# The attention's last twelve steps: third-group magnitudes on ScalarE, their triangle on POOL, heads in the weighing's bank

## The chip, the cores and the metric

The program runs on one core of a Trainium2 chip. The metric is the device time of one execution in microseconds. Three runs of the kernel before took 408.25, 408.61 and 410.2 us, the median is 408.61 us.

## The reference: what is computed

Tokens are 4 batches of 512 rows with 128 channels. Three layers follow each other, each with a residual:

```python
x = x + 0.5 * ffn(layernorm(x))      # top-1 of 8 experts, 128 -> 512 -> 128
x = x + attention(layernorm(x))
x = x + 0.5 * ffn(layernorm(x))
```

The attention has 16 heads of 8 channels and two score matrices per head, over a causal mask:

```python
L   = q @ k.T  * scale;   L_y = q @ k_y.T * scale
agg = sum(exp(clip(L_y, -15, 15)) * mask, axis=-1) + EPS
r   = log(abs(L) + EPS) - log(agg + EPS)
w   = softplus(r) * mask
out = (w / (sum(w, axis=-1) + EPS)) @ v
```

softplus(log(a) - log(b)) is log(1 + a/b), so the kernel scales q by 1/agg, forms the scores a second time, takes their absolute value, and takes log(1 + that). These are the weights of the values.

## The kernel before

Every engine has its own instruction list, written out by hand; what orders them against each other is semaphores. The attention is one loop over steps (`for s in range(END_STEP)`, 50 steps) that each engine's list follows. One step deals with two heads (a head pair), 8 steps make a batch. In step s the kernel forms the first scores of pair s ("A", for agg) and, 12 steps later (`LAG`), the second scores of pair v = s - 12 ("B", for the weights). So steps 0 to 11 have only A, 12 to 31 have both, 32 to 43 (v = 20 to 31, "the last twelve steps") have only B, and 44 to 49 are the tail, into which the second FFN's routing is already woven.

The B scores of a pair, by tiles of 128 keys, come in three groups: g = 0 (keys tile 0, 2 x 512 columns), g = 1 (tiles 3 and 1, 2 x 512) and g = 2 (tile 2, 2 x 256). TensorE writes each group into one of three PSUM slots of two banks (`scores_b`, L1807), when the group before it in that slot has been read (`slot_free`). VectorE reads it with a bitwise AND against a mask (`abs_scores`, L1412): it clears the sign and, in the tiles on the diagonal, everything above it. ScalarE takes log(1 + w) in two parts (`logs`, L1039): part 0 is group 0, part 1 is groups 1 and 2 together. In steps 12 to 31 ScalarE itself reads group 2 (`magnitudes`, L1060, an Abs), without a mask, and POOL clears the part above the diagonal after the logarithm (`lower_triangle`, L817); in the last twelve steps VectorE does all three groups.

Two pairs (four heads) are weighed together by TensorE (`weigh`, L1829, four pieces): in an even step pieces 0 and 1, in the odd step after it pieces 2 and 3; the fourth piece (keys tile 2) is the one that needs the triangle. ScalarE copies the sums out of bank 6 (`av_out`, L1078), TensorE turns them (`weighed_t`, L1843), VectorE copies the turned heads out (`heads_out`, L1432). In the last steps the turned heads go to a bank of the slot that group 2 uses (`ao_bank`, `HEADS_IN`), so the next pair's first piece waits only for ScalarE's copy (`s_aot`).

Per batch other work is put between: agg_sums, scale_q (L729) and TensorE's transpose of the scaled queries (L1886) in steps 32 and 33 for batch 3; then the queries are split in three bf16 terms (VectorE L1454 rounds, L1457 forms the remainder, POOL L778 and L780 the other two terms) and SP stores them by 8 DMAs that TensorE waits for in step 36. POOL then computes a short series (`query_part`, L735 to L743): for batches 1 and 2 (`MIDDLE`) one part in each of four steps, for batch 3 all four parts in step 33. When a batch's last heads are out, POOL normalises them (L793 to L796), TensorE turns and projects them (L1899, L1905), and VectorE adds the residual (L1505).

POOL's list in one step of the loop begins so:

```python
for s in range(END_STEP):
    if 0 < s - LAG <= STEPS - LAG:
        lower_triangle(s - LAG - 1)
    ...                       # agg sums, scaled q, terms, series, normalising
```

Of the kernel before, what the change touches and what calls it, by code (L numbers as in the profile page):

```python
# [95 lines left out]
TURN_AT = ((NB - 1) * HP + Q_AT + 8, (NB - 1) * HP + Q_AT + 9, STEPS + LAG - 1, (NB - 1) * HP + X_AT)  # L96

MIDDLE = (1, 2)
ROUTE_TILES = ((0, 8), (8, 16)), ((0, 8), (8, 16))
SCORE_BANKS, RANK_BANKS, INDEX_BANK, COEF_BANK = ((2, 3), (3, 2)), ((4, 5), (5, 4)), 2, 3  # L100

# [38 lines left out]

def by_act(v, g):

    return v + LAG < STEPS and g == 2


def dve_reads(n):
# [14 lines left out]
def slot(n):  # L161

    return n % 2 if n < 3 * TWO_SLOTS else (n + 2) % 3


def ao_fill(v):

    return b_fill(v, 2) if v < STEPS else fills_before(v + LAG)


def ao_shared(v):

    return v + 3 + LAG >= STEPS


def ao_bank(v):

    return 2 * slot(ao_fill(v + 3)) if ao_shared(v) else AV_BANK


HEADS_IN = {ao_fill(v + 3): v + 2 for v in range(0, STEPS, 2) if ao_shared(v)}


def build(nc, x_in, wattn_in, wg_in, w1_in, w2_in, b2_in, out):
# [4 lines left out]
    with ctx:  # L189
# [363 lines left out]
        def _(pool):  # L553
# [283 lines left out]
                    third_term(m)  # L837

            for s in range(END_STEP):
                if 0 < s - LAG <= STEPS - LAG:  # L840
                    lower_triangle(s - LAG - 1)
                for b in range(NB):
                    at = s - b * HP
                    if at == (R_AT if b else A_AT):
                        agg_sums(b)
                    if at == R_AT and not LAG <= s < STEPS:
                        scale_q(b)
                    if at == Q_AT + (b in MIDDLE):
                        scaled_q_terms(b)
                    if at == (C_AT - 4 if b else C_AT - 5):  # L850
                        value_sums(b)
                    if at == V_AT:
                        key_counts(b)
                    if at == N_AT and s >= STEPS:
                        normalise(b)
                terms(s)
                for b in range(NB):
                    at = s - b * HP
                    if b in MIDDLE:
                        if at in (Q_AT + 2, Q_AT + 3, Q_AT + 4, Q_AT + 6):  # L860
                            query_part(b, min(at - Q_AT - 2, QUERY_PARTS - 1))
                    elif at == Q_AT:
                        for part in range(QUERY_PARTS):
                            query_part(b, part)
                if LAG <= s < STEPS:
                    for g in DIRECT:
                        clip_and_mask(s, g)
                    for b in range(NB):
                        at = s - b * HP
                        if at == R_AT:  # L870
                            scale_q(b)
                        if at == N_AT:
                            normalise(b)
# [8 lines left out]
        def _(act):  # L882
# [150 lines left out]
            def logs(v, part):  # L1033

                act.wait_ge(s_read, dve_reads(b_fill(v, (0, 2)[part])))
                if part == 1 and by_act(v, 2):
                    act.wait_ge(s_mag, v + 1)
                w = weights(v)[:, :, (0, SEQ)[part]:(SEQ, HEAD_W)[part]]
                act.activation(w, w, ACT.Ln, bias=1.0, scale=1.0).then_inc(s_ln, 1)  # L1039
# [40 lines left out]
            for s in range(END_STEP):  # L1080
                v = s - LAG
                if LAG <= s < STEPS:
                    for b in MIDDLE:
                        if s - b * HP == Q_AT + 1:
                            scaled_q(b)
                    if leaving(v) is not None:
                        av_out(leaving(v))
                    if v:
                        logs(v - 1, 1)
                    logs(v, 0)  # L1090
                    if s > LAG:
                        late(s - 1)
                    direct_exponentials(s, 1)
                    exponentials(s, 0)
                    magnitudes(v)
                    direct_exponentials(s, 2)
                else:
                    if s > STEPS and leaving(v) is not None:
                        av_out(leaving(v))
                    if 1 <= v <= STEPS:  # L1100
                        logs(v - 1, 1)
                    if 0 <= v < STEPS:
                        logs(v, 0)
                if s < LAG:
                    for g in range(3):
                        exponentials(s, g)
                after(s)
                for b in range(2):
                    if s == TURN_AT[b]:
                        copy_xnt(2, b, b + 1, XNT1)  # L1110
                if s == TURN_AT[2] + 1:
                    copy_xnt(2, 2, 3, XNT1)
                if s == LN_EARLY:
                    deviations(4)
                if s == LN_EARLY + 1:
                    normal_rows(0, 6, 3)
# [8 lines left out]
        def _(dve):  # L1125
# [299 lines left out]
            def heads_out(v):  # L1425

                dve.wait_ge(s_aotp, v // 2 + 1)
                w = 2 * (HD + 1)
                bank = ao_bank(v)
                for par in range(2):  # L1430
                    at = v % HP * (HD + 1) + par * HP * (HD + 1)
                    dve.tensor_copy(  # L1432
                        AO.rearrange("p i h c -> p i (h c)")[:, :, at:at + w],
                        PS[:, bank, AO_COL:AO_COL + TB * 2 * w].rearrange("p (i r) -> p i r", i=TB)
                        [:, :, par * w:(par + 1) * w]).then_inc(s_ao, 1)

            def v_prefix(b):
# [9 lines left out]

            def scaled_q_terms(b):

                if b not in MIDDLE:  # L1450
                    dve.wait_ge(s_qt, b + 1)
                    if b:
                        dve.wait_ge(s_qps, STACK_DMAS * b)
                    dve.tensor_copy(QP3[:, 0, :], PS[:, 7, :]).then_inc(s_qhi, 1)  # L1454

                dve.wait_ge(s_qhi, b + 1)
                dve.tensor_tensor(QREM, PS[:, 7, :], QP3[:, 0, :], ALU.subtract).then_inc(s_qrem, 1)  # L1457
# [92 lines left out]
            for s in range(END_STEP):  # L1550
                v = s - LAG
                if v == 1:

                    dve.wait_ge(s_lo, 12)
                if LAG <= s < STEPS:
                    full_step(s)
                    continue
                if s == STEPS:
                    direct_sums(s - 1, 1)
                    direct_sums(s - 1, 2)  # L1560
                for g in range(3):
                    if 0 <= v < STEPS:
                        abs_scores(v, g)
                    if g == 2 and leaving(v) is not None:
                        heads_out(leaving(v))
                    if s < STEPS:
                        clip_scores(s, g)
                    between(s, g)
                after(s)
                if s == LN_EARLY - 1:  # L1570
                    variance(4)
                if s == LN_EARLY:
                    inverse(4)
                    route_scores(1, 0)
# [10 lines left out]
        def _(pe):  # L1585
# [182 lines left out]
            def slot_free(n):  # L1768
# [4 lines left out]
                elif n >= 2:  # L1773
# [5 lines left out]
                        pe.wait_ge(s_mag, of + 1)  # L1779
                    else:  # L1780
                        pe.wait_ge(s_read, dve_reads(before))
                    if n - 3 in HEADS_IN:

                        pe.wait_ge(s_ao, HEADS_IN[n - 3])

            def scores_a(s, g):
                b, hp, n = s // HP, s % HP, a_fill(s, g)
# [26 lines left out]
            def weigh(v, piece):  # L1814

                j = WEIGH_TILES[piece]
                pe.wait_ge(s_ln, 2 * v + (3 if piece == 0 else 4))
                if j == 2 and by_act(v, 2):
                    pe.wait_ge(s_low, v + 2)
                if piece == 0 and v and ao_shared(v - 2):  # L1820
                    pe.wait_ge(s_aot, v // 2)
                elif piece == 0 and v:
                    pe.wait_ge(s_ao, v)
                b = v // HP
                for u in (v, v + 1):
# [9 lines left out]
            def weighed_t(v):  # L1835

                pe.wait_ge(s_aot, v // 2 + 1)
                if ao_shared(v):
                    slot_free(ao_fill(v + 3))
                used = ident[:, :].rearrange("p (q r) -> p q r", r=QUAD)[:, :, 0:HD + 1]  # L1840
                for i in range(TB):
                    at = AO_COL + i * 4 * (HD + 1)
                    last = pe.matmul(PS[:, ao_bank(v), at:at + 4 * (HD + 1)],  # L1843
                                     AOT[:, i * P:(i + 1) * P], used, start=True, stop=True)
                last.then_inc(s_aotp, 1)

# [63 lines left out]
            for s in range(END_STEP):  # L1910
# [64 lines left out]

                if s == LN_EARLY - 1:
                    pe.wait_ge(s_read, dve_reads(fills_before(END_STEP) - 1))
                    gate(1, 0, 0, 2)
                if s == LN_EARLY:
                    gate(1, 0, 2, 8)  # L1980

                    idle_products(6)
                if s == LN_EARLY + 1:

                    idle_products(3)
                if s == LN_EARLY + 2:

                    ranks(1, 0)
# [50 lines left out]
```

## Time and profile before

| | us |
|---|---|
| median of three runs | 408.61 |
| the profiled execution | 409.16 |
| its span, from the first to the last instruction | 407.3 |
| TensorE busy in the span | 326.3 |
| VectorE busy | 295.5 |
| ScalarE busy | 289.1 |
| POOL busy | 209.0 |

The profile calls the engines PE (TensorE), DVE (VectorE), ACT (ScalarE), POOL (GpSimd) and SP (the queue that issues DMAs). A row of the timeline gives the start, the length of the piece, the engine, the line, the operation with its shapes, how many instructions are merged, and in square brackets how long the engine stood idle before it and who released it. On ScalarE and VectorE the next instruction starts up to 0.1 us before the one ahead has ended, so starts tell more than sums of lengths. PEclk is the granted TensorE clock: 1.00 is 2.4 GHz and 0.50 is 1.2 GHz.

### The profile page before, as it was taken

Reading aid. Unit: us, or ns where it says so; the run is one execution under the profiler, and the core shown is the slowest. Engines: PE = TensorE matmul, PEld = TensorE weight load, DVE = VectorE, ACT = ScalarE, POOL = GpSimd, SP = SyncE. Lnnn points to the kernel's source line nnn. Section 1 sums busy time; section 2 is a strip of 40 time slices with the busy share of each in tenths; the row PEclk is TensorE's granted clock in tenths of the full one; section 3 lists DMA queues with packets and bytes.
Section 4 is the critical chain, followed back from the end, with each engine's and each line's share of the span. In section 5 each row is a group of like instructions: output and inputs, shape, how many; then the busy total and the mean of one; then the engine's idle time right before and its main releaser. Section 6 shows DMA issues by size and latency. Waiting matters only on the chain.

```text
span 407.3 us, 8267 instructions
## 1 busy us (share of the span) xinstructions
PE 326.3 (80%) x2412; PEld 194.3 (48%) x2412; DVE 295.5 (73%) x628; ACT 289.1 (71%) x686; POOL 209.0 (51%) x348
## 2 busy tenths in 40 slices
PE   6879999995776545778877688788878998899992
PEld 6639999642243211213323223242334454499992
DVE  5664443288879988999998989989998747644431
ACT  2915556324989999999998989995667658255561
POOL 6575645300335475677776766784540014765542
PEclk9989999996589955868968958888999899899997
DMA  8786755134478989003000030000300086577640
GB/s 250 262 239 187 215 167 164 45 105 137 130 203 219 227 206 211 0 2 85 22 1 2 0 105 1 2 0 3 103 2 2 0 253 214 170 210 209 167 133 28
DMA packets 37993, 47.61 MB, mean 117 GB/s; under 512 B 4288, under 2 KB 26816, under 8 KB 37696
## 3 DMA queue, kind: packets, MB, share of 16 engines
q1 hardware_dynamic: 33616, 36.20, 33.1%
q0 software_dynamic: 2560, 6.30, 5.3%
q10 hardware_dynamic: 1776, 4.60, 3.4%
q8 instruction: 21, 0.34, 0.4%
q14 instruction: 20, 0.16, 0.1%
HBM read 24.02 MB, written 6.29 MB: 74 GB/s over the span
## 4 chain that ended last, share of the span: by engine, by line
PE 42%; DVE 21%; ACT 15%; issue 7%; DMA 6%; POOL 4%; SPq 2%; ACTq 1%; POOLq 0%; DVEq 0%
PE PS L1673 11%; PE PS L1683 10%; PE PS L1829 6%; DVE R L1412 6%; ACT R L1039 4%; ACT R L1029 4%; ACT CL L1029 4%; DVE CL L1397 3%; PE PS L1807 3%; PE PS L1607 3%; DVE agg L1421 2%; DMA R<-rows_d,R 2%; SPq L507 2%; ACT R L1049 2%; PE PS L1792 2%
## 5 line engine op out<-in xcount | busy, mean ns | idle before, releaser
L1412 DVE TENSOR_TENSOR R<-PS,MB 128x1024 int32<-128x1024 int32 (+1 forms) x76 | 84.6, 1132 | 12.3 <-PE PS L1807 11.7
L1039 ACT ACTIVATE R<-R 128x1024 f32<-128x1024 f32 x64 | 78.6, 1273 | 9.3 <-DVE R L1412 9.3
L916 ACT ACTIVATE R<-PS,R 128x128 f32<-128x128 f32 x184 | 52.6, 368 | 40.7 <-PE PS L1673 40.7
L1792 PE MATMUL PS<-R 64*128 64x512 bf16 (+3 forms) x256 | 40.2, 368 | 29.1 <-DVE CL L1397 15.7
L1829 PE MATMUL PS<-R,V 128*32 128x256 f32 (+3 forms) x512 | 56.0, 540 | 4.0 <-ACT R L1039 4.0
L1807 PE MATMUL PS<-QPS,R 64*128 64x512 bf16 (+3 forms) x256 | 38.0, 347 | 22.7 <-DVE CL L1397 18.1
L1673 PE MATMUL PS<-R 128*128 (+1 forms) x368 | 51.2, 282 | 1.4 <-DVE R L1278 0.9
L1683 PE MATMUL PS<-R 128*128 (+1 forms) x368 | 48.8, 276 | 0.7 <-ACT R L916 0.7
L1673 PEld LDWEIGHTS PS<-R 128*128 128x128 f32 x368 | 44.6, 191 | 4.2 <-issue 1.5
L1683 PEld LDWEIGHTS PS<-R 128*128 128x128 f32 x368 | 44.7, 192 | 1.1 <-ACT R L916 1.1
L1397 DVE SCALAR_TENSOR_TENSOR CL<-PS,MA 128x1024 f32<-128x1024 f32 x32 | 38.9, 1215 | 6.8 <-PE PS L1792 6.4
L1792 PEld LDWEIGHTS PS<-R 64*128 64x128 bf16 x256 | 11.5, 100 | 65.4 <-DVE CL L1397 21.3
L803 POOL TENSOR_SCALAR R<-R 128x1024 f32<-128x1024 f32 (+1 forms) x40 | 33.0, 826 | 18.7 <-ACT R L1049 17.8
L1029 ACT ACTIVATE CL<-CL 128x512 f32<-128x512 f32 x64 | 39.9, 633 | 3.6 <-DVE CL L1397 3.5
L1421 DVE TENSOR_REDUCE agg<-R 128x2 f32<-128x768 f32 (+2 forms) x60 | 38.9, 679 | 3.1 <-POOL R L810 3.0
L674 POOL DMA_INDIRECT R<-rows_d,R x32 | 31.7, 990 | 17.2 <-PE PS L1673 6.0
L1807 PEld LDWEIGHTS PS<-QPS,R 64*128 64x128 bf16 x256 | 10.9, 99 | 61.5 <-DVE CL L1397 35.6
L1297 DVE SCALAR_TENSOR_TENSOR R<-R,scoef (+1 forms) x46 | 16.3, 354 | 27.9 <-DVE R L1303 26.1
L1049 ACT ACTIVATE R<-PS 128x1024 f32<-128x1024 f32 (+1 forms) x40 | 32.7, 818 | 2.0 <-PE PS L1792 1.2
L1303 DVE SCALAR_TENSOR_TENSOR R<-PS,scoef,R 128x128 f32 (+1 forms) x46 | 16.1, 351 | 23.7 <-PE PS L1683 23.5
L1631 PE MATMUL PS<-onesb 128*128 128x512 bf16 x120 | 31.5, 419 | 0.0
L1029 ACT ACTIVATE R<-R 128x384 f32<-128x384 f32 (+2 forms) x72 | 28.9, 411 | 0.0
(189 smaller groups left out, 554.4 us busy)
## 6 DMA issues: line engine op xcount, KB each, us to landing
R<-w SPq DMA_DIRECT2D x38, 258.0 KB, 3.6
R<-R SPq DMA_DIRECT2D x32, 128.0 KB, 2.4
R<-R SPq DMA_DIRECT2D x16, 256.0 KB, 6.3
QPS<-R SPq DMA_DIRECT2D x32, 128.0 KB, 2.4
R<-w ACTq DMA_DIRECT2D x8, 258.0 KB, 4.3
rows_d<-X SPq DMA_DIRECT2D x8, 256.0 KB, 4.2
R<-w ACTq DMA_DIRECT2D x1, 2048.0 KB, 8.8
rows_d<-R SPq DMA_DIRECT2D x8, 256.0 KB, 2.5
```

The lines of the kernel that those rows point to most:

```text
L916: last = act.activation(HT[:, k % 2, c * P:(c + 1) * P], PS[:, k % 2, c * P:(c + 1) * P], ACT.Gelu, bias=W1[:, k, F + c:F + c + 1])
L1029: act.activation(e, e, ACT.Exp, scale=SCALE, accum_out=aggf[:, ds(s + (2 * i + par) * STEPS, 1)])\
L1039: act.activation(w, w, ACT.Ln, bias=1.0, scale=1.0).then_inc(s_ln, 1)
L1049: act.activation(CL[g][:, :, :], PS[:, SLOTS[slot(a_fill(s, g))], 0:Y_N[g]], ACT.Exp, scale=SCALE)\
L1397: dve.scalar_tensor_tensor(out=CL[g][:, :, :], in0=PS[:, SLOTS[slot(a_fill(s, g))], 0:n], scalar=-CLIP, in1=spread(mask, 1, 2), op0=ALU.ma ...
L1412: dve.tensor_tensor(weights(v)[:, :, at:at + n].bitcast(i32), PS[:, SLOTS[slot(b_fill(v, g))], 0:n].bitcast(i32), spread(mask, 1, 2), ALU. ...
L1421: last = dve.reduce_sum(agg[:, i, :, s:s + 1].rearrange("p r o -> p (r o)"), CL[g][:, :, at:at + (i + 1) * P], axis=AX)
L1673: last = pe.matmul(PS[:, s % 2, c * P:(c + 1) * P], W1[:, s % RING, c * P:(c + 1) * P], XT[:, ds(e * (-P) + P * s, P)], start=True, stop=True)
L1683: last = pe.matmul(PS[:, 6 + s % 2, 0:P], HT[:, s % 2, c * P:(c + 1) * P], W2[:, ds(e * F + c * P, P)], start=c == 0, stop=c == FC - 1)
L1792: last = pe.matmul(PS[:, SLOTS[slot(n)], :][:, par, at:at + (i + 1) * P], QS[rows, hp, (b * TB + i) * P:(b * TB + i + 1) * P], YS[rows, hp ...
L1807: last = pe.matmul(PS[:, SLOTS[slot(n)], :][:, par, at:at + w], KS[rows, hp, (b * TB + j) * P:(b * TB + j + 1) * P], QPS[rows, (b + 1) % 2 ...
L1829: last = pe.matmul(PS[quad:quad + QUAD, AV_BANK, j * P:SEQ], VF[:, head:head + QUAD], weights(u)[:, par, J_OFF[j]:J_OFF[j] + SEQ - j * P], ...
```

## The change

It acts on the last twelve steps.

- `by_act` holds for group 2 in every step. VectorE's list loses its 12 third `abs_scores`; ScalarE's list has `magnitudes(v)` behind the two logarithms of each of these steps; POOL's has `lower_triangle` at the beginning of 12 more steps; and the fourth piece of every weighing waits for POOL.
- `ao_fill`, `ao_shared`, `ao_bank` and `HEADS_IN` are gone. The turned heads stay in bank 6, and the first piece of the next pair waits for VectorE's copies (`s_ao`).
- The first rounding of batch 3's scaled queries goes from VectorE to ScalarE (`scaled_q`, behind the magnitudes of step 33).
- Nine idle products of the tail write bank 5 instead of bank 6.

```diff
+ROUNDED = (1, 2, 3)
 def by_act(v, g):
-    return v + LAG < STEPS and g == 2
+    return g == 2
...
-def ao_bank(v):
-    return 2 * slot(ao_fill(v + 3)) if ao_shared(v) else AV_BANK
...
 # POOL
-                if 0 < s - LAG <= STEPS - LAG:
+                if 0 < s - LAG <= STEPS:
                     lower_triangle(s - LAG - 1)
 # ScalarE
                     if 0 <= v < STEPS:
                         logs(v, 0)
+                        magnitudes(v)
+                    if s == (NB - 1) * HP + Q_AT:
+                        scaled_q(NB - 1)
 # VectorE
-                bank = ao_bank(v)
-                        PS[:, bank, AO_COL:...
+                        PS[:, AV_BANK, AO_COL:...
-                if b not in MIDDLE:
+                if b not in ROUNDED:
-                    if 0 <= v < STEPS:
+                    if 0 <= v < STEPS and not by_act(v, g):
                         abs_scores(v, g)
 # TensorE
-                if j == 2 and by_act(v, 2):
+                if j == 2:
                     pe.wait_ge(s_low, v + 2)
-                if piece == 0 and v and ao_shared(v - 2):
-                    pe.wait_ge(s_aot, v // 2)
-                elif piece == 0 and v:
+                if piece == 0 and v:
                     pe.wait_ge(s_ao, v)
...
-                if ao_shared(v):
-                    slot_free(ao_fill(v + 3))
...
+                    pe.wait_ge(s_mag, STEPS)
                     gate(1, 0, 0, 2)
...
-                    idle_products(6)
+                    idle_products(6, RANK_BANKS[1][0])
```

POOL's list from the last operations of the series of batch 3 (step 33) to the first value sum (step 39) stands so before; L740 to L743 end the series, L766 and L771 are the key counts of step 36, L793 to L796 the normalising of step 37.

```order
L740 TENSOR_SCALAR rt<-rt 128x64
L742 TENSOR_TENSOR rt<-rt 128x64
L743 TENSOR_SCALAR ck<-rt 128x64
L766 TENSOR_TENSOR rt<-ck,seen 128x64
L771 TENSOR_SCALAR rt<-rt 128x64
L793 TENSOR_TENSOR rt<-rt,R 128x64
L794 TENSOR_TENSOR R<-R 128x512
L796 TENSOR_TENSOR R<-R,rt 128x512
L755 TENSOR_TENSOR R<-V 128x128
```

And so after, where all lines have moved up by 17 and the triangle is L800. Between the triangle of step 33 and those of steps 34 to 36 stand the two terms of the scaled queries (L761, L763) and the eleven operations of the series; the last three of them are shown.

```order
L723 TENSOR_SCALAR rt<-rt 128x64
L725 TENSOR_TENSOR rt<-rt 128x64
L726 TENSOR_SCALAR ck<-rt 128x64
L800 AFFINE_SELECT R<-R 128x2x128 x3
L749 TENSOR_TENSOR rt<-ck,seen 128x64
L754 TENSOR_SCALAR rt<-rt 128x64
L800 AFFINE_SELECT R<-R 128x2x128
L776 TENSOR_TENSOR rt<-rt,R 128x64
L777 TENSOR_TENSOR R<-R 128x512
L779 TENSOR_TENSOR R<-R,rt 128x512
L800 AFFINE_SELECT R<-R 128x2x128 x2
```

Three triangles (of steps 34, 35 and 36) have come in directly behind the series, one ahead of the normalising and two behind it.

ScalarE's list at the same place, before: the copy out of step 33 (L1078) and the logarithms of steps 33 and 34, 768 columns for groups 1 and 2, 512 for group 0.

```order
L1078 ACTIVATE R<-PS 128x512
L1039 ACTIVATE R<-R 128x2x768
L1039 ACTIVATE R<-R 128x2x512
L1039 ACTIVATE R<-R 128x2x768
L1039 ACTIVATE R<-R 128x2x512
L1078 ACTIVATE R<-PS 128x512
```

After, with L1061 for the copy out, L1022 for the logarithms, L1043 for the magnitudes and L1050 for the rounding of the scaled queries:

```order
L1061 ACTIVATE R<-PS 128x512
L1022 ACTIVATE R<-R 128x2x768
L1022 ACTIVATE R<-R 128x2x512
L1043 ACTIVATE R<-PS 128x2x256
L1050 ACTIVATE R<-PS 128x512
L1022 ACTIVATE R<-R 128x2x768
L1022 ACTIVATE R<-R 128x2x512
L1043 ACTIVATE R<-PS 128x2x256
L1061 ACTIVATE R<-PS 128x512
```

One magnitude has come in behind each step's logarithms, and the rounding behind the magnitudes of step 33.

## Rows read from the trace of the kernel before

**Rows 1.** Busy time by stretch: start:end, length, then each engine's, clock, DMA
```profile
277.10:293.41 16.31, 12.91 (x116) 5.64 (x113) 15.63 (x27) 9.53 (x9) 7.79 (x20) 0.94 0.24 66
293.41:326.40 32.99, 28.80 (x262) 12.65 (x262) 28.54 (x47) 23.92 (x24) 5.03 (x10) 0.95 0.01 2
```
**Rows 2.** Groups by form, 277 to 327 us: count, busy us, mean ns, idle before
```profile
L1412 DVE TENSOR_TENSOR R<-PS,MB 128x1024 int32<-128x1024 int32 x24 | 28.6, 1214 | 3.3 <-PE PS L1807 3.1
L1039 ACT ACTIVATE R<-R 128x1536 f32<-128x1536 f32 x12 | 17.7, 1479 | 3.4 <-DVE R L1412 3.4
L1039 ACT ACTIVATE R<-R 128x1024 f32<-128x1024 f32 x12 | 12.6, 1054 | 5.9 <-DVE R L1412 5.9
L1412 DVE TENSOR_TENSOR R<-PS,MB 128x512 int32<-128x512 int32 x12 | 8.2, 684 | 1.7 <-PE PS L1807 1.7
```
**Rows 3.** Busy time by stretch, from copy-out to copy-out: PE, PEld, DVE, ACT, POOL
```profile
297.20:305.49 8.29, 5.96 (x64) 2.57 (x60) 7.60 (x11) 5.99 (x7) 4.08 (x7) 1.00 0.01 2
305.49:312.23 6.74, 6.35 (x68) 3.20 (x64) 5.76 (x9) 5.34 (x5) 0.00 (x0) 1.00 0.01 2
312.23:321.85 9.62, 8.16 (x65) 3.20 (x62) 8.53 (x18) 6.58 (x7) 0.00 (x0) 0.82 0.00 0
321.85:329.63 7.78, 7.03 (x61) 3.69 (x62) 3.32 (x7) 4.89 (x6) 0.00 (x0) 1.00 0.46 124
```
**Rows 4.** Groups by form, 254 to 277 us: ScalarE's magnitudes and POOL's triangle
```profile
L1060 ACT ACTIVATE R<-PS 128x512 f32<-128x512 f32 x4 | 2.4, 594 | 0.0
L817 POOL TENSOR_SCALAR_AFFINE_SELECT R<-R 128x256 f32<-128x256 f32 x4 | 1.6, 406 | 1.5 <-ACT R L1039 1.5
```
**Rows 5.** Timeline of ScalarE: two copies of the weighed heads
```profile
289.64 0.60 ACT L1078 ACTIVATE R<-PS 128x512 f32<-128x512 f32 x1 [0.21 <-PE PS L1829]
...
297.20 0.60 ACT L1078 ACTIVATE R<-PS 128x512 f32<-128x512 f32 x1 [1.01 <-PE PS L1829]
```
**Rows 6.** Timeline of POOL: terms, first and last of eleven series operations
```profile
287.28 0.61 POOL L778 CAST R<-R 128x512 bf16<-128x512 f32 x1 [4.15 <-DVE R L1457]
287.97 1.17 POOL L780 TENSOR_TENSOR R<-R 128x512 bf16<-128x512 f32 x1
289.22 0.37 POOL L735 TENSOR_SCALAR rt<-rt 128x64 f32<-128x64 f32 x1
...
293.37 0.37 POOL L743 TENSOR_SCALAR ck<-rt 128x64 f32<-128x64 f32 x1
```
**Rows 7.** Timeline of VectorE: absolute values of steps 32 and 33, the remainder
```profile
277.10 2.94 DVE L1412 TENSOR_TENSOR R<-PS,MB 128x1024 int32<-128x1024 int32 x3
...
282.69 2.92 DVE L1412 TENSOR_TENSOR R<-PS,MB 128x1024 int32<-128x1024 int32 x3
...
286.52 0.69 DVE L1457 TENSOR_TENSOR R<-PS,R 128x512 f32<-128x512 f32 x1
```
**Rows 8.** Timeline of TensorE: weighings, the wait for query DMAs, turned heads
```profile
288.72 0.86 PE L1829 MATMUL PS<-R,V 128*32 128x128 f32 x16
...
293.41 0.39 PE L1807 MATMUL PS<-QPS,R 64*128 64x512 bf16 x2 [0.58 <-DMA QPS<-R]
...
306.14 1.08 PE L1843 MATMUL PS<-ident,R 128*128 128x36 f32 x8 [0.39 <-ACT R L1078]
...
310.20 0.85 PE L1829 MATMUL PS<-R,V 128*32 128x384 f32 x8
```
**Rows 9.** Busy time of TensorE alone by stretch, granted clock, DMA share and rate
```profile
205.20:207.10 1.90, 0.00 (x0) 1.00 0.01 4
207.60:217.30 9.70, 9.19 (x56) 0.50 0.01 2
257.60:259.55 1.95, 0.03 (x3) 1.00 0.00 0
261.95:265.30 3.35, 2.98 (x18) 0.50 0.00 0
```

More of the change, by code:

```diff
@@ L163, in slot @@
     return n % 2 if n < 3 * TWO_SLOTS else (n + 2) % 3
[L166 to L173, printed above, removed]
-def ao_bank(v):
-    return 2 * slot(ao_fill(v + 3)) if ao_shared(v) else AV_BANK
-HEADS_IN = {ao_fill(v + 3): v + 2 for v in range(0, STEPS, 2) if ao_shared(v)}
 def build(nc, x_in, wattn_in, wg_in, w1_in, w2_in, b2_in, out):
@@ L1035, in logs @@
                 act.wait_ge(s_read, dve_reads(b_fill(v, (0, 2)[part])))
-                if part == 1 and by_act(v, 2):
+                if part == 1:
                     act.wait_ge(s_mag, v + 1)
@@ L1433, in heads_out @@
                         AO.rearrange("p i h c -> p i (h c)")[:, :, at:at + w],
-                        PS[:, bank, AO_COL:AO_COL + TB * 2 * w].rearrange("p (i r) -> p i r", i=TB)
+                        PS[:, AV_BANK, AO_COL:AO_COL + TB * 2 * w].rearrange("p (i r) -> p i r", i=TB)
                         [:, :, par * w:(par + 1) * w]).then_inc(s_ao, 1)
@@ L1448, in scaled_q_terms @@
             def scaled_q_terms(b):
-                if b not in MIDDLE:
+                if b not in ROUNDED:
                     dve.wait_ge(s_qt, b + 1)
-                    if b:
-                        dve.wait_ge(s_qps, STACK_DMAS * b)
                     dve.tensor_copy(QP3[:, 0, :], PS[:, 7, :]).then_inc(s_qhi, 1)
@@ L1781, in slot_free @@
                         pe.wait_ge(s_read, dve_reads(before))
-                    if n - 3 in HEADS_IN:
-                        pe.wait_ge(s_ao, HEADS_IN[n - 3])
             def scores_a(s, g):
@@ L1842, in weighed_t @@
                     at = AO_COL + i * 4 * (HD + 1)
-                    last = pe.matmul(PS[:, ao_bank(v), at:at + 4 * (HD + 1)],
+                    last = pe.matmul(PS[:, AV_BANK, at:at + 4 * (HD + 1)],
                                      AOT[:, i * P:(i + 1) * P], used, start=True, stop=True)
@@ L1980, in _ @@
                     gate(1, 0, 2, 8)
-                    idle_products(6)
+                    idle_products(6, RANK_BANKS[1][0])
                 if s == LN_EARLY + 1:
-                    idle_products(3)
+                    idle_products(3, RANK_BANKS[1][0])
                 if s == LN_EARLY + 2:
```

## The prediction

> **What bounds the kernel now.** I read the profile from coarse to fine: the busy time of each engine in stretches of the attention's last steps, the groups of instructions in these steps, the same busy times pair of steps by pair of steps, then the order of time on ScalarE, POOL, VectorE and TensorE, and last the granted clock around TensorE's idle spells. The change acts from 277.1 us (step 32) to about 326.4 us (step 43). There VectorE is the fullest engine: 15.63 us of the first 16.31 us and 28.54 us of the next 32.99 us [rows 1]; its absolute values alone are 24 of 1.214 us and 12 of 0.684 us [rows 2]. ScalarE has 9.53 and 23.92 us there, POOL 7.79 and 5.03 us [rows 1]. So there is something to win on VectorE, and ScalarE has room. But no engine is full by itself in the later part: in the four pairs of steps from 297.2 us TensorE is busy 5.96 of 8.29, 6.35 of 6.74, 8.16 of 9.62 and 7.03 of 7.78 us [rows 3]. The pairs turn in a ring: ScalarE copies the weighed heads out, takes two pairs of logarithms, TensorE weighs the next two heads with them, and ScalarE copies again. What counts is which link of this ring is late.
>
> **The change, part by part.**
>
> Third group's magnitudes. VectorE loses 12 instructions of 0.684 us [rows 2]. ScalarE gets 12 of the kind that took 0.594 us each in the steps before [rows 4], about 0.5 us each when something follows directly, since the next one starts before the one ahead has ended. Per pair of steps ScalarE then has one copy out (0.60 us [rows 5]), two times 1.479 + 1.054 us of logarithms [rows 2] and two magnitudes: 6.85 us by the durations, some 6.2 us when they overlap in this way. It then waits about 0.6 us for TensorE's last weighing, so the pair cannot be shorter than some 6.85 us. Before, it took 6.74 to 9.62 us [rows 3].
>
> The triangle on POOL. Twelve more instructions of 0.406 us [rows 4], behind ScalarE's logarithms and ahead of the fourth weighing of each pair. By themselves they fit: POOL is busy 5.03 of 32.99 us in the later steps [rows 1]. But POOL works in the order that the program gives it, and in step 33 it has, for the last batch, all eleven small operations of the query series at once. In the trace before they stand from 289.22 to 293.74 us, and ahead of them the two terms of the scaled queries from 287.28 us [rows 6]; from the end of the remainder on VectorE (286.52 + 0.69 = 287.21 us [rows 7]) to the last of them are 6.53 us. The order after puts the triangle of step 34 behind these eleven. Before, nobody waited for the series. Now the fourth weighing of step 35 waits for that triangle, and TensorE's whole list stands behind it.
>
> When does that triangle come? VectorE's step 32 is 0.61 us shorter (2.94 us for the three absolute values less 2.33 for the two [rows 7]), so its first absolute values of step 33 end at 283.3 instead of 283.9 us. ScalarE follows with the logarithm (1.0), the new magnitudes (0.5) and the last rounding (0.6): 285.45 us. The remainder ends 0.7 us later, at 286.2 us, 1.0 us earlier than before. Plus 6.53 gives 292.7, plus 0.41 gives 293.1 us. TensorE would be ready for it at about 288.5 us: before, the third and fourth weighing ran from 288.72 to 289.58 us [rows 8]. So it stands idle for some 4.6 us, and the weighing ends at 293.6 instead of 289.58: **+4.0 us**.
>
> From there to the next copy out (before: 289.64 to 297.20 us, 7.56 us [rows 3, 5]) the work after is, at full clock: the value sums 1.05, scores 0.33, value sums 0.85, turned heads 1.0, scores 0.25, then ScalarE's magnitudes 0.55 and logarithms 1.45, the second weighing 0.85, scores 0.32, third and fourth weighing 0.8 us: 7.45 us (estimates from the starts in the trace, the weighings and turned heads being 1.08, 0.85 and 0.86 us by [rows 8]). That is **-0.1 us**; the 0.58 us that TensorE waited for the query DMAs at 293.41 us [rows 8] is inside the 7.56 and goes, because the DMAs now start 1.0 us earlier and TensorE comes later.
>
> The clock. Two idle spells of TensorE of 1.9 us each (0.00 and 0.03 us busy) were followed, 0.5 and 2.4 us after their end, by the granted clock falling from 1.00 to 0.50, for 9.70 us in the one case and 3.35 us in the other [rows 9]; those two levels are 2.4 and 1.2 GHz. An idle spell of 4.6 us is longer than either. I expect TensorE to come out of it at the half clock, and just there its own work, 4.0 us at full clock up to the scores that ScalarE needs next, is the path. All of it at half clock costs 4.0 us, none 0; a half-clock stretch of 4 us costs half of it, which I take: **+2.0 us**.
> The Trainium skill says in "TensorE: Matmul & The Clock Gate", "Part 1: The HAM clock gate", that "the default state is throttled, and activity releases the throttle". The rows above agree. By that rule the half clock after so long a gap is the expected case, which gives the +2.0 us; without the rule and the rows the sum would be 2.0 us less, and that is a rival below.
>
> The remaining pairs. 8.29 us: its long link was the last heads of batch 2, which VectorE copied only after its third absolute values; without these the copy comes about 1.1 us earlier, ScalarE's second logarithms then set the pair, at some 7.5: -0.75. 6.74 us: TensorE set it, ScalarE now does: +0.1. 9.62 us: it held a half-clock stretch (mean 0.82 [rows 3]) and VectorE's residual ahead of the first absolute values. The residual is now off the path, but ScalarE has also two copies of turned rows there: 8.35 at full clock, 9.2 with half of one; I take -0.85. 7.78 us: the third scores come late in it, behind the value sums, whoever reads them: 0. Together **-1.5 us**. The bounds are a loss of 2.0 us (half of the 8 new magnitudes of 0.5 us standing in the ring) and a gain of 32.43 - 4 x 6.85 = 5.0 us; I stay in the middle, because in no pair does VectorE's work alone set the length.
>
> Heads in the weighing's bank. The next pair's first weighing now waits until VectorE has copied the heads, not only until ScalarE has copied the sums. VectorE's two copies are done some 0.5 us after the turned heads; TensorE has 0.55 us of scores between them, and the weighing waits for later logarithms anyway. Nothing is queued behind it that is worse off: 0, at worst 0.3 us per pair if VectorE is late. The other bank of the idle products changes neither their number nor their place: 0. The last rounding on ScalarE has been priced above (remainder 1.0 us earlier, of use only if the triangle were not in the way); taking the copy from VectorE saves 0.68 us on an engine that then waits.
>
> Sum: +4.0 - 0.1 + 2.0 - 1.5 = **+4.4 us**. The profiled execution took 409.16 us (span 407.3 and 1.86 around it), so it would be 413.6. It lies 0.55 us above the median of the runs, 408.61; the forecast of the median is **413.0 us**.
>
> **The rivals.**
> *The stall, but at full clock:* the same without the 2.0 us: 408.61 + 2.4 = 411.0 us. For it: after some gaps the clock came back within 3.35 us, and part of this may fall into the idle spell itself. Against it: both spells of the rows, less than half as long, cost a half-clock stretch after their end.
> *The stall and a long half clock:* as with the 9.70 us stretch [rows 9], the whole 4.0 us path runs at half: 408.61 + 6.4 = 415.0 us. For it: after the stall ScalarE and TensorE take turns and TensorE has gaps.
> *Faster:* the triangle of step 34 reaches TensorE in time. Place: POOL between the remainder and that triangle. It decides as soon as POOL needs less than about 2.3 us (from 286.2 to 288.5) instead of 6.5. Then the stall, the value-sum path and the clock term go; what is left are the query DMAs, 1.0 us earlier at step 36, and the 1.5 us of the pairs: 408.61 - 2.5 = 406.1 us. For it: spans on POOL are rough, and the series is made of 64-element operations. Against it: their starts are 0.4 us apart over eleven operations, each waiting for the one before, and nothing in the change shortens them.
> *No change:* the stall costs its 4.0 - 0.1 us, the clock nothing, and the pairs give back 3.9 of their bound of 5.0 us: 408.6 us. For it: VectorE's relief in the later steps is 8 x 0.684 = 5.5 us. Against it: ScalarE's own list, which leaves a pair no shorter than 6.85 us only where nothing else stands in it, and three of the four pairs have something else.
>
> **How the numbers follow.** The forecast with the half-clock term has 0.50 (its own range 411.9 to 414.6), the full clock 0.20, the long half clock 0.15, faster 0.09, no change 0.06. Two runs of this kernel can be told apart from about 0.5%, 2.0 us. Faster than 406.6: 0.08. Within 406.6 to 410.7: no change, the edge of faster and a third of the full-clock case, 0.14. Slower: 0.78. The range goes from 410.0 (the full-clock case with 1 us more won) to 415.5 (the long half clock).
>
> **What would show it.** POOL: the triangle of step 34 starts directly behind the eleventh series operation, near 292.7 us, and TensorE's fourth weighing waits for POOL for 4 to 5 us just ahead of it, the longest wait of the stage. The granted clock reads 0.50 after it. ScalarE's magnitudes stand at about 0.59 us, 12 more of them, and VectorE's busy time in the stage is some 8 us lower. The copies out after 301 us follow each other in about 7.5, 6.9, 8.4 to 9.2 and 7.8 us. The forecast is wrong if TensorE does not wait for POOL at step 35, if the wait is under 2 us, or if ScalarE makes the pairs longer than before.

## The result and the profile after

Four runs of the changed kernel took 410.76 to 415.32 us, median 414.16; four of the kernel before beside them took 405.6 to 410.2, median 408.43. The ratio is 1.0128, with a 95% interval of 1.0086 to 1.017: **the change makes the kernel slower**, by 5.2 us (3.5 to 6.9). The profiled execution is the slowest of the four, 415.32 us with a span of 413.4 us, 6.1 us more than before; its parts add up to more than the 5.2 us of the runs.

The place is the one that the order of POOL's list points to. POOL's timeline from the terms of the scaled queries to the triangle of step 34 (start, length, engine, line, operation, and the idle time ahead with its releaser):

```profile
285.49 0.61 POOL L761 CAST R<-R 128x512 bf16<-128x512 f32 x1 [3.08 <-DVE R L1440]
...
287.45 0.37 POOL L718 TENSOR_SCALAR rt<-rt 128x64 f32<-128x64 f32 x1
...
291.59 0.37 POOL L726 TENSOR_SCALAR ck<-rt 128x64 f32<-128x64 f32 x1
291.91 0.42 POOL L800 TENSOR_SCALAR_AFFINE_SELECT R<-R 128x256 f32<-128x256 f32 x1
```

The two terms and the eleven operations stand as in [rows 6], 1.8 us earlier (0.66 of them because the execution came to the stage earlier, see below), and the triangle starts directly behind the eleventh. TensorE's timeline in the same stretch shows who waits for it:

```profile
284.19 1.07 PE L1807 MATMUL PS<-R,V 128*32 128x512 f32 x8 [1.11 <-DVE R L1417]
...
287.23 0.43 PE L1807 MATMUL PS<-R,V 128*32 128x128 f32 x8
292.47 1.08 PE L1807 MATMUL PS<-R,V 128*32 128x256 f32 x8 [4.81 <-POOL R L800]
293.48 2.08 PE L1834 MATMUL PS<-V,tri 128*128 128x512 f32 x2
```

Between the third and the fourth weighing, which were one uninterrupted piece before [rows 8], TensorE now stands for 4.81 us. TensorE's waits over the stage (engine and line, waited for, total us, times, longest) put it first:

```profile
PE PS L1807 <- POOL R L800: 4.8, 1, 4.8
PE PS L1807 <- ACT R L1022: 2.8, 5, 0.8
PE PS L1807 <- DVE R L1417: 1.7, 2, 1.1
```

The granted clock of TensorE in and behind the stall (start:end, length, busy us and count, clock, DMA share and rate):

```profile
287.60:292.40 4.80, 0.06 (x4) 0.95 0.54 153
292.40:302.10 9.70, 9.63 (x42) 0.50 0.00 0
```

It is the pattern of [rows 9] again: an idle spell, then 9.7 us at 0.50 with TensorE busy all the while. The value sums at 293.48 us took 2.08 us in it.

The stage as a whole and the four pairs from the third copy on, in the order PE, PEld, DVE, ACT, POOL, clock, DMA; they answer to [rows 1] and [rows 3]:

```profile
276.46:332.70 56.24, 45.95 (x378) 20.00 (x374) 37.01 (x61) 39.59 (x46) 16.61 (x38) 0.86 0.08 21
304.41:312.06 7.65, 5.89 (x64) 2.57 (x60) 5.98 (x8) 6.92 (x9) 3.35 (x5) 1.00 0.00 0
312.06:319.12 7.06, 6.42 (x68) 3.20 (x64) 5.45 (x10) 6.32 (x8) 1.68 (x4) 1.00 0.01 2
319.12:328.23 9.11, 8.08 (x65) 3.28 (x62) 6.45 (x14) 7.44 (x10) 0.81 (x2) 0.81 0.00 1
328.23:335.96 7.73, 7.02 (x61) 3.68 (x62) 2.71 (x6) 5.48 (x6) 1.45 (x4) 1.00 0.45 131
```

VectorE's work in the stage went from 15.63 + 28.54 = 44.17 us [rows 1] to 37.01, ScalarE's from 33.45 to 39.59. The relief is there, and it bought little. From copy-out to copy-out, before and after (us):

| from the copy of | before | after | difference |
|---|---|---|---|
| 280.62 / 279.96 | 9.02 | 13.65 | +4.63 |
| 289.64 / 293.61 | 7.56 | 10.80 | +3.24 |
| 297.20 / 304.41 | 8.29 | 7.65 | -0.64 |
| 305.49 / 312.06 | 6.74 | 7.06 | +0.32 |
| 312.23 / 319.12 | 9.62 | 9.11 | -0.51 |
| 321.85 / 328.23 | 7.78 | 7.73 | -0.05 |
| sum | 49.01 | 56.00 | +7.0 |

The execution after came to this stage 0.66 us earlier, for reasons ahead of the stage; +6.3 us of the stage are left at its end, of the span's 6.1.

### The profile page after: what moved, and what is told of

Read it like the earlier page. It is cut to its first block, busy times and chain, and to the rows that moved or that the text cites. A ratio compares the mean times of both kernels' runs of the same rounds, so it can differ in the third digit from the quotient of the medians.

```text
span 413.4 us, 8286 instructions
## 1 busy us (share of the span) xinstructions
PE 329.8 (80%) x2412; PEld 196.0 (47%) x2412; DVE 287.9 (70%) x615; ACT 295.2 (71%) x699; POOL 213.7 (52%) x360
## 4 chain that ended last, share of the span: by engine, by line
PE 43%; DVE 22%; ACT 17%; issue 7%; DMA 4%; POOL 4%; ACTq 1%; POOLq 0%; DVEq 0%; SPq 0%
PE PS L1656 11%; PE PS L1666 9%; PE PS L1807 6%; DVE R L1398 6%; ACT R L1012 5%; ACT CL L1012 4%; ACT R L1022 4%; DVE CL L1383 3%; PE PS L1787 3%; PE PS L1590 3%; DVE agg L1407 3%; DMA R<-rows_d,R 2%; PE PS L1819 2%; ACT R L1032 2%; PE PS L1772 2%
## 5 line engine op out<-in xcount | busy, mean ns | idle before, releaser
L1398 DVE TENSOR_TENSOR R<-PS,MB 128x1024 int32<-128x1024 int32 x64 | 77.4, 1218 | 22.6 <-PE PS L1787 22.3
L1022 ACT ACTIVATE R<-R 128x1024 f32<-128x1024 f32 x64 | 78.4, 1272 | 3.6 <-DVE R L1398 3.3
L1807 PE MATMUL PS<-R,V 128*32 128x256 f32 (+3 forms) x512 | 57.4, 549 | 9.3 <-POOL R L800 4.8
L800 POOL TENSOR_SCALAR_AFFINE_SELECT R<-R 128x256 f32<-128x256 f32 x32 | 13.0, 407 | 44.4 <-ACT R L1022 44.3
```

The lines of the kernel that those rows point to most:

```text
L1398: dve.tensor_tensor(weights(v)[:, :, at:at + n].bitcast(i32), PS[:, SLOTS[slot(b_fill(v, g))], 0:n].bitcast(i32), spread(mask, 1, 2), ALU. ...
L1807: last = pe.matmul(PS[quad:quad + QUAD, AV_BANK, j * P:SEQ], VF[:, head:head + QUAD], weights(u)[:, par, J_OFF[j]:J_OFF[j] + SEQ - j * P], ...
```

## The experiments

The theory is that of the prediction: the eleven small operations on POOL hold up the triangle of step 34, TensorE's fourth weighing waits for it, and the idle spell costs half clock on top. The rivals are that the wait is there but ScalarE's longer list is the loss, that the heads' shared bank is, or that the clock adds nothing. All ratios are to the kernel before, timed on the same chip in the same rounds.

**The series spread.** The changed kernel, with the series of batch 3 in four parts in steps 35, 36, 37 and 39, as batches 1 and 2 have it.

```diff
-                    if b in MIDDLE:
+                    if b in ROUNDED:
```

> The changed kernel, but the series of batch 3 on POOL is spread over steps 35, 36, 37 and 39 as it is for batches 1 and 2, so that nothing but the two terms stands ahead of the triangle of step 34. Theory (the series holds back the triangle, TensorE stands still and comes out at the half clock): the wait of 4.81 us for POOL goes below 0.5 us, no half clock from 292 to 302 us, time 0.5 to 3 us below before, near 406 us (ratio about 0.994). Rival (the new magnitudes on ScalarE, or the heads' wait in the weighing's bank, make the pairs longer): the time stays at 411 to 414 us although TensorE no longer waits for POOL.

Measured: 406.74 us, ratio 0.9949 (0.9925 to 0.9974). The third and fourth weighing are one piece again, with no wait for POOL:

```profile
290.33 0.86 PE L1807 MATMUL PS<-R,V 128*32 128x128 f32 x16
```

Behind it the clock is full, as expected. But this execution has a half-clock stretch too, ahead of the weighing, with TensorE busy 5.42 of 6.00 us:

```profile
284.00:290.00 6.00, 5.42 (x29) 0.50 0.33 84
290.00:304.00 14.00, 11.66 (x114) 0.99 0.14 41
```

**The series one step later**, whole, behind the triangle of step 34:

```diff
-                    elif at == Q_AT:
+                    elif at == Q_AT + (b == NB - 1):
```

> The changed kernel, but all eleven series operations of batch 3 stand in one piece in step 34, behind that step's triangle, instead of in step 33 ahead of it. The next triangle that a weighing needs is then two steps away. Theory (only the place of the series counts, not its 4.5 us of POOL time): the same time as with the spread series within 1 us, near 406 us, wait for POOL under 0.7 us. Rival (POOL has too much work in these steps, wherever it stands): a wait of 2 us or more for a triangle in step 35 or 37 and a time of 410 us or more.

Measured: 406.13 us, ratio 0.9943 (0.9915 to 0.9972). POOL's timeline of this kernel, with the triangle ahead of the first operation of the series:

```profile
288.35 0.41 POOL L800 TENSOR_SCALAR_AFFINE_SELECT R<-R 128x256 f32<-128x256 f32 x1
288.85 0.37 POOL L718 TENSOR_SCALAR rt<-rt 128x64 f32<-128x64 f32 x1
```

And TensorE's timeline, from the fourth weighing to the value sums:

```profile
288.91 0.64 PE L1807 MATMUL PS<-R,V 128*32 128x256 f32 x8 [0.21 <-POOL R L800]
289.48 1.13 PE L1834 MATMUL PS<-V,tri 128*128 128x512 f32 x2
```

The wait is 0.21 us instead of 4.81, the value sums take 1.13 instead of 2.08, and the kernel is faster than the one before. All the rest of the change is still in it; so the loss comes from the place of the series, with the stall and what follows from it: 1.0128 to 0.9943, some 7.5 us. The half clock is not gone from the stage here either; it comes later, from 300.0 us, where nothing waits for the series:

```profile
300.00:303.40 3.40, 3.30 (x22) 0.51 0.00 0
```

**The control:** the kernel before, with the series one step later by the same edit.

> The kernel before, with nothing changed but the place of batch 3's series on POOL: in step 34 instead of step 33. Control for the two runs with a moved series. Theory (the series matters only where a triangle stands behind it, and the kernel before has none there): the same time as before within 1 us (ratio 0.997 to 1.003). Rival (the series disturbs something else, say the split of the scaled queries or VectorE, so that moving it gains in any kernel): 1.5 us or more faster than before.

Measured: 408.96 us, ratio 1.000 (0.9973 to 1.0027). Where no triangle stands behind the series, its place makes no difference that can be told.

**Half of the series.** The changed kernel, with five of the eleven operations in step 33 and six in step 35.

```diff
-                    elif at == Q_AT:
+                    elif b == NB - 1 and at in (Q_AT, Q_AT + 2):
+                        for part in ((0, 1), (2, 3))[at > Q_AT]:
+                            query_part(b, part)
+                    elif b == 0 and at == Q_AT:
```

> The changed kernel with five of the eleven series operations of batch 3 in step 33 as changed, and six in step 35, behind that step's triangle. Theory: the wait of TensorE for the triangle falls by the six operations, 2.46 us, from 4.81 to 2.3 to 2.7 us; the clock still falls, since idle spells of 1.9 us were followed by that before; time about half way between the changed kernel and the moved series, 409 to 411 us, ratio about 1.004. Rival (the length of the stall does not matter, it is the clock that costs): 412 to 414 us. Other rival (a stall of this size is taken up by later slack): 406 to 407 us.

Measured: 408.05 us, ratio 1.0003 (0.9981 to 1.0026). TensorE's weighing in the timeline:

```profile
290.06 0.64 PE L1810 MATMUL PS<-R,V 128*32 128x256 f32 x8 [2.37 <-POOL R L800]
```

And TensorE's busy time and clock in the wait and behind it:

```profile
287.70:290.00 2.30, 0.00 (x0) 1.00 0.73 208
290.00:300.00 10.00, 8.97 (x84) 1.00 0.10 27
```

Six operations fewer took 2.44 us off the wait (4.81 to 2.37), 0.41 us for one. The time came out lower than expected. In the profiled execution the clock stayed at 1.00 behind this spell, which would account for it: the wait is paid, the half clock is not. Against the series one step later the ratio is 0.006 higher, 2.45 us (1.0 to 3.9 with the two intervals), where the wait is 2.16 us longer, so a wait at this place seems to be paid about in full.

**TensorE kept busy.** The changed kernel, with 20 idle products (128 x 512) ahead of the waiting weighing.

```diff
+                if v == STEPS - LAG and j == 2:
+                    pe.wait_ge(s_qrem, NB)
+                    pe.wait_ge(s_xr, NB - 2)
+                    idle_products(20, 7)
```

> The changed kernel with 20 idle products of 512 columns put on TensorE (into the free bank 7) just ahead of the weighing that waits for the triangle. The stall stays, but TensorE is busy for about 4.3 of its 4.8 us. Theory (about half of the loss is the half clock after the stall): the granted clock stays at 1.00 from 292 to 302 us, time 2 to 4 us below the changed kernel, 410 to 412 us, still slower than before. Rival (the loss is the stall alone, the half clock is hidden behind ScalarE): the same time as the changed kernel, 414 us.

Measured: 410.7 us, ratio 1.006 (1.0032 to 1.0087). TensorE's timeline there:

```profile
287.22 4.90 PE L1614 MATMUL PS<-onesb 128*128 128x512 bf16 x20
292.05 0.64 PE L1811 MATMUL PS<-R,V 128*32 128x256 f32 x8
```

And its busy time and clock, during the products and behind them:

```profile
287.20:292.00 4.80, 4.80 (x24) 0.91 0.28 77
292.00:302.00 10.00, 9.03 (x85) 1.00 0.01 2
```

Behind the products TensorE runs at full clock, and the next cycle is 7.52 us (292.75 to 300.27) instead of 10.80. The size was badly chosen: in this execution, which came to the stage 2.2 us earlier than the changed kernel's, the triangle was done at 289.75 + 0.42 = 290.17 us, so the products overran the stall by 1.9 us. **The changed kernel again**, in later rounds, for the comparison with this one:

> The changed kernel as it is, timed again beside the other two, so that the run with idle products can be set against a tighter value. Theory: ratio 1.010 to 1.016, 412.5 to 415 us, and TensorE again waits 4.5 to 5 us for the triangle of step 34. Rival (the first timing was disturbed): a ratio under 1.008.

Measured: 413.82 us, ratio 1.012 (1.0087 to 1.0152). Its wait was 3.23 us, less than expected, though the triangle came as late: TensorE was at half clock already ahead of the stall and arrived at 289.2 us. The half clock behind it was shorter too, and the next cycle took 8.51 us (293.57 to 302.08):

```profile
292.44 1.08 PE L1807 MATMUL PS<-R,V 128*32 128x256 f32 x8 [3.23 <-POOL R L800]
```

```profile
289.20:292.40 3.20, 0.00 (x1) 0.96 0.44 124
292.40:295.60 3.20, 3.16 (x14) 0.51 0.00 0
```

These rounds ran on another chip, with a median of 408.49 us for the kernel before against 408.38. Keeping TensorE busy is worth 413.82 - 410.7 = 3.1 us by the medians and 0.006 x 408.5 = 2.5 us by the ratios, 0.7 to 4.2 us with the two intervals. So the clock behind the stall costs something, but how much is not settled. The overrun works against the gain, and the profiles don't place it: from the first logarithms of step 32 to the last copy out the stage takes 56.29 us with the products, and 58.25 and 55.83 us in the two profiles of the changed kernel.

The Trainium skill says in "TensorE: Matmul & The Clock Gate", "Part 1: The HAM clock gate", that throttling is the default and that activity lifts it. These kernels agree in part: with the products the clock behind the gap is 1.00, without them it was 0.50 and 0.51. But in the first profile of the changed kernel 9.63 us of work in 9.70 us did not lift it, nor did the 9.19 us of [rows 9], and in the half of the series 2.30 us without a product did not bring it down.

**The heads alone.** The kernel before, with the turned heads always in bank 6 and the idle products in bank 5.

```diff
-    return v + 3 + LAG >= STEPS
+    return False
...
-                    idle_products(6)
+                    idle_products(6, RANK_BANKS[1][0])
...
-                    idle_products(3)
+                    idle_products(3, RANK_BANKS[1][0])
```

> The kernel before with another part of the change alone: the turned heads stay in the weighing's bank, and the next pair's first weighing waits for VectorE's copies; VectorE still does all three groups. Theory: VectorE copies the heads only after its third absolute values, so here the wait can show: TensorE waits 0 to 0.5 us per pair, time the same as before to 2.5 us slower (ratio 1.000 to 1.006). Rival (this wait is what cost the changed kernel its time): 4 us or more slower.

Measured: 411.61 us, ratio 1.0079 (1.0048 to 1.011). TensorE's waits over the stage, the first row:

```profile
PE PS L1829 <- DVE R L1432: 6.5, 5, 1.7
```

The first weighing of each pair waits for VectorE's copies of the heads, 1.71, 0.97, 1.54, 1.71 and 0.60 us: there the three absolute values of a step stand ahead of the copies on VectorE (282.66 to 285.58 us, the copy at 285.50). With the magnitudes on ScalarE two of the five waits are left (1.11 and 0.63 us after). The other half by itself, magnitudes on ScalarE with the heads still in the score slots, wasn't tried, so what it is worth alone stays open.

**The rounding.** The kernel before, with only the first rounding of batch 3 on ScalarE:

```diff
+ROUNDED = (1, 2, 3)
...
+                    if s == (NB - 1) * HP + Q_AT:
+                        scaled_q(NB - 1)
...
-                if b not in MIDDLE:
+                if b not in ROUNDED:
...
-                    if b:
-                        dve.wait_ge(s_qps, STACK_DMAS * b)
```

> The kernel before with one part of the change alone: ScalarE does the first rounding of batch 3's scaled queries. Theory (the eight query DMAs begin earlier, and TensorE's wait of 0.58 us for them in step 36 shrinks): 0 to 0.6 us faster (ratio 0.9985 to 1.000), not to be told from no change. Rival (that rounding is the long link of the first four steps): 1 us or more faster.

Measured: 407.18 us, ratio 0.9962 (0.9934 to 0.9991). And the changed kernel with that rounding back on VectorE (`ROUNDED = (1, 2)`):

> The changed kernel with the first rounding of batch 3's scaled queries given back to VectorE; magnitudes, triangles and heads as changed. Theory (the rounding only moves the moment at which the series can begin): the remainder ends 0.1 to 0.5 us later or earlier, the stall is 4.5 to 5.5 us, time within 1.5 us of the changed kernel. Rival (the rounding on ScalarE, between the magnitudes and the next logarithms, costs the time): 2 us or more below the changed kernel.

Measured: 412.63 us, ratio 1.0116 (1.0067 to 1.0165). TensorE's scores of step 36 in the first of these:

```profile
291.94 0.65 PE L1808 MATMUL PS<-QPS,R 64*128 64x256 bf16 x4
```

And the waiting weighing in the second:

```profile
289.72 1.08 PE L1807 MATMUL PS<-R,V 128*32 128x256 f32 x8 [2.95 <-POOL R L800]
```

Alone, the rounding removes the 0.58 us wait for the query DMAs [rows 8] and gains 1.55 us, with an interval of 0.4 to 2.7. But the cycle that held the wait is no shorter, 7.55 us (289.03 to 296.58) after 7.56: TensorE's second weighing in it now waits 0.54 us for ScalarE. In the profile the stage is shorter in the first cycle (8.61 after 9.02 us), the third (8.01 after 8.29) and the fifth (8.76 after 9.62), and the fifth ran at full clock in this execution, where before it held a half-clock stretch [rows 3]:

```profile
311.34:320.10 8.76, 6.65 (x65) 3.10 (x62) 8.43 (x18) 6.57 (x8) 0.00 (x0) 1.00 0.00 0
```

So how much of the gain is the rounding's is not shown. With the rounding back on VectorE the changed kernel's wait for the triangle was 2.95 us instead of the 4.5 to 5.5 expected, since TensorE came to it at half clock, as in the second profile of the change; and in this kernel the rounding is worth nothing that can be measured.

**Two attempts at a better version**, both on the series one step later. The copy of the weighed heads by VectorE instead of ScalarE, from step 33 on, between the absolute values of groups 0 and 1:

```diff
-                    if s > STEPS and leaving(v) is not None:
-                        av_out(leaving(v))
...
+                    if g == 1 and s > STEPS and leaving(v) is not None:
+                        ...
+                        dve.tensor_copy(AOT, PS[:, AV_BANK, :]).then_inc(s_aot, 1)
```

> The changed kernel with the series one step later, and from step 33 on VectorE instead of ScalarE copies the weighed heads out of the bank (0.6 to 0.7 us, six times), between its first and second absolute values of the odd steps. Theory (without the stall ScalarE's list sets the pairs at 7.06 us and more): pairs 0.3 to 0.6 us shorter, 1 to 2.5 us faster than with the series moved alone, near 404.5 us, ratio about 0.990. Rival (TensorE's weighings and their waits set the pairs): no gain, 406 us; or VectorE's copy comes later than ScalarE's and the pairs get longer, 407 us or more.

Measured: 414.78 us, ratio 1.0147 (1.0106 to 1.0188). TensorE's turned heads in steps 33 and 41:

```profile
283.62 1.92 PE L1821 MATMUL PS<-ident,R 128*128 128x36 f32 x8 [4.04 <-DVE R L1546]
...
316.74 1.92 PE L1821 MATMUL PS<-ident,R 128*128 128x36 f32 x8 [2.65 <-DVE R L1546]
```

The copy stands behind VectorE's residual and moments there (279.91 to 281.86 us), and TensorE waits 8.4 us in four times for it, where ScalarE's copies cost 1.6. This is the same fault as that of the change, on another engine.

The moments of batches 1 and 2 one step later, so that VectorE copies the heads in time:

```diff
+                    if b in MIDDLE and at == X_AT + 1:
+                        moments(b)
...
-                        moments(b)
+                        if b not in MIDDLE:
+                            moments(b)
```

> The changed kernel with the series one step later (as in the run with the series moved alone), and with VectorE's moments of batches 1 and 2 (four statistics and four aggregates, about 1.2 us) in step 33 and 41, behind the heads, instead of at the end of steps 32 and 40. Theory (in steps 33 and 41 the first logarithms, and the heads that the next weighing waits for, are late because VectorE has the residual and the moments ahead of them): TensorE's waits for the heads (1.11 and 0.64 us) go below 0.3 us, the pairs with those steps 0.5 to 1 us shorter, 1 to 2 us faster than with the series moved alone, near 404.5 us, ratio about 0.990. Rival (ScalarE's list and the query DMAs set these pairs): the same as with the series moved alone, ratio 0.994.

Measured: 407.04 us, ratio 0.9952 (0.9916 to 0.9987). The first weighings of steps 34 and 42 show no wait for the heads:

```profile
283.21 1.94 PE L1810 MATMUL PS<-R,V 128*32 128x512 f32 x8
...
313.34 1.07 PE L1810 MATMUL PS<-R,V 128*32 128x512 f32 x8
```

The two waits, 1.7 us together, are gone, and the time is that of the version without this edit (0.9943) within what can be told apart. The first of the two weighings ran at half clock here (1.94 us), and TensorE came to it later for that; the second, at full clock, shows the edit better. The version to keep is the change with the series a step later, or spread: both beat both kernels.

## Why the prediction was right, step by step

**The stall: right in place, cause and size.** From the start of step 32 to the end of the triangle were forecast 293.1 - 277.1 = 16.0 us; it took 292.33 - 276.46 = 15.87. The wait was forecast at 4.6 us and was 4.81. The cycle grew by 4.63 instead of 4.0 us; 0.44 of that is the clock, which had fallen already when the weighing began: it took 1.08 us, and 0.64 with the series a step later. That the series is the cause was argued from the order alone; the spread and the shifted series, with the control, show it.

**The work behind it: right.** Forecast was 7.45 us at full clock, -0.1. The spread series, the shifted series and the idle products ran this cycle at full clock in 7.52 us.

**The clock: right in kind, its size open.** The term was +2.0 us, half of a path of 4.0. In the profiled execution the second cycle was 10.80 us against 7.52 at full clock, 3.3 us more, beside the 0.44 in the weighing; that is the rival with the long half clock (415.0 forecast, 415.32 this execution). The executions vary here: in the second profile of the change the same cycle cost 1.0 us more than 7.52, and with the rounding back on VectorE 1.7 (9.22 us, 290.85 to 300.07). Over the runs, the 7.5 us between the shifted series and the change less 4.6 us of wait leave 2.9 us, 0.9 to 5.0 with the intervals, as an estimate. The 2.0 us lie among these, but half of the path was a choice and not a reading, so that it came out near is in part luck.

**The pairs: right in sign, too large.** Forecast -1.5 us together; measured -0.64 + 0.32 - 0.51 - 0.05 = -0.88. The third of them holds a half-clock stretch as before (clock 0.81 and 0.82). With the series spread it is 8.03 us (321.52 - 313.49) and the four sum to 30.48 against 32.43 [rows 3], -1.95, but there a pair at full clock stands against one with half clock. In the run with the rounding alone the four pairs have VectorE's list of before and all run at full clock; they sum to 31.30 us (296.58 to 327.88). At like clock the relief of VectorE is thus worth 0.8 to 0.9 us. No pair was as short as 6.85 us, and only the second one became longer, by 0.32.

**The heads: mis-sized.** Forecast were 0, at worst 0.3 us a pair. The change has waits of 1.11 and 0.63 us, and the edit alone costs 3.2 us (2.0 to 4.5). The step took the copies to be done 0.5 us after the turned heads, without looking at what VectorE has in its list ahead of them in the steps with a residual and moments. In the change these waits lie ahead of the stall or beside ScalarE's work: without them the shifted version gained nothing that can be told.

**The rounding: right in the change, open alone.** It was called of use only if the triangle were not in the way; taking it back moves 1.012 to 1.0116, nothing.

**The rival "faster" had its price right in the sum, not in its terms.** It was 406.1 us if the triangle came in time; with the series moved the runs gave 406.74 and 406.13. Its condition failed: POOL needs 6.47 us from its first term to the last operation (285.49 to 291.96), not 2.3. Of its 2.5 us, the 1.0 us for the query DMAs does not show, since the cycle with their wait takes 7.52 us in both versions after 7.56, and the pairs give 0.8 us at like clock. The shifted version has 0.40 us more in the first cycle (8.62 after 9.02); the rest is not placed by these profiles, and that the sum came so near is in part luck. "No change" falls with the pairs: they gave 0.9 us back, not 3.9.

**The sum.** Forecast +4.4 us; the runs gave +5.2, with an interval of 3.5 to 6.9. The stall carries it and was read from the order of POOL's list; the terms beside it were off by some tenths to about one us.

## What to carry to other kernels

Work that is moved to an engine with much free time brings its place in that engine's list with it: read what stands ahead of it there, and who waited for that so far. A clump of small operations that nobody waits for costs nothing until something urgent is put behind it; moving it by one step turned +1.3% into -0.6%. Price a stall of TensorE with what its clock does after it, and before giving a bank to two users look at what the one who frees it does first.

## What the hardware showed

A gap of TensorE does not cost the clock each time: 2.30 us without a product left it at 1.00 for the next 10 us, and 4.81 us were followed by 9.7 us at 0.50, though TensorE was busy 9.63 us of them; in another execution a gap of 3.2 us was followed by 3.2 us. The half clock also came in profiles without the stall: in the version with later moments TensorE had a mean of 0.54 over 7 us with 6.94 us busy (280 to 287 us), with the series spread 0.50 over 6 us with 5.42 us busy, and with the series a step later 0.51 over 3.4 us. A single profile therefore doesn't price the clock; the ratio over many runs does, as far as its interval allows.
